# Two token blocks in the split feed-forward layers, with the third attention laid out in pieces between their units

**Profile.** How to read it: one execution, slowest core, us unless ns; L and a number is a source line. 1 busy time by engine, 2 the same in 40 slices (tenths; PEclk the granted TensorE clock), 3 DMA queues, 4 the chain that set the end, 5 groups by cost and what they waited for, 6 DMA issues and landing times.

```text
span 911.1 us, 15540 instructions
## 1 busy us (share of the span) xinstructions
PE 780.0 (86%) x5472; PEld 591.4 (65%) x5472; DVE 573.9 (63%) x1230; ACT 383.6 (42%) x738; POOL 242.1 (27%) x358
## 2 busy tenths in 40 slices
PE   4988768588999999999967884999673999899996
PEld 3666635356777777777754663788563996666764
DVE  4879433772566676666665788233786346388885
ACT  2453111246333333333352121343336423499995
POOL 5101510355222222222225125021420130033430
PEclk9989779689999999999986555899885558999999
DMA  9500000001111111111020000010000000011111
GB/s 368 179 2 1 1 1 0 1 1 36 35 36 51 52 35 52 40 47 52 17 58 23 2 1 0 13 35 23 1 1 1 5 14 12 1 35 35 37 33 47
DMA packets 10762, 31.46 MB, mean 35 GB/s; under 512 B 1432, under 2 KB 2608, under 8 KB 10104
## 3 DMA queue, kind: packets, MB, share of 16 engines
q1 hardware_dynamic: 10568, 29.72, 10.3%
q0 software_dynamic: 144, 1.05, 0.3%
HBM read 29.71 MB, written 1.05 MB: 34 GB/s over the span
## 4 chain that ended last, share of the span: by engine, by line
PE 61%; DVE 18%; ACT 12%; issue 6%; POOL 2%; DMA 1%; ACTq 1%; DVEq 0%; POOLq 0%
PE ps L491 57%; ACT kpair_r L983 3%; ACT act_s L1251 3%; DVE x L1357 3%; DVE xn L1279 2%; DVE st L1360 2%; DVE probs L1392 1%; DVE mx L1391 1%; ACT kpair L1207 1%; DMA x<-x_dram 1%; PE ps L505 1%; PE ps L534 1%; ACT vpair L983 1%; POOL mid_t L389 1%; DVE mv L1361 1%
## 5 line engine op out<-in xcount | busy, mean ns | idle before, releaser
L491 PE MATMUL ps<-qT_r,probs_r 128*128 128x512 f32 x640 | 185.2, 394 | 4.2 <-DVEq L1363 3.1
L491 PEld LDWEIGHTS ps<-qT_r,probs_r 128*128 128x128 f32 x640 | 120.9, 189 | 30.8 <-issue 3.2
L1080 ACT ACTIVATE act_s<-ps 128x512 f32<-128x512 f32 x72 | 43.0, 598 | 122.1 <-PE ps L491 122.1
L491 PE MATMUL ps<-probs_r 128*128 128x512 f32 x224 | 90.4, 444 | 2.4 <-DVE hid_h_r L1462 2.4
L1570 DVE TENSOR_TENSOR mid_t<-act_s,ps 128x512 f32<-128x512 f32 x56 | 38.5, 687 | 73.7 <-ACT act_s L1080 73.7
L346 POOL TENSOR_SCALAR ve<-mv 128x1 f32<-128x1 f32 x64 | 16.0, 250 | 206.7 <-DVE mv L1361 202.1
L491 PE MATMUL ps<-xn_r,probs_r 128*128 128x512 f32 x224 | 68.9, 389 | 0.0
L491 PE MATMUL ps<-kpair_r,probs_r 128*128 128x512 f32 x192 | 64.8, 446 | 1.5 <-DVE kpair_r L1771 1.5
L983 ACT ACTIVATE probs_r<-hid_h 128x512 fp32r<-128x512 f32 x56 | 35.4, 633 | 66.8 <-DVE hid_h L1578 66.8
L368 POOL TENSOR_TENSOR probs_r<-wring,probs_r 128x512 fp32r<-128x512 f32 x28 | 36.4, 1299 | 101.5 <-ACT probs_r L983 101.4
L491 PEld LDWEIGHTS ps<-vpair,probs 128*64 128x64 f32 x1024 | 51.1, 206 | 8.1 <-issue 7.2
(11 more groups left out here) (258 smaller groups left out, 1608.3 us busy)
## 6 DMA issues: line engine op xcount, KB each, us to landing
wring<-w_dram SPq DMA_DIRECT2D x28, 384.0 KB, 3.1
wring<-w_dram SPq DMA_DIRECT2D x24, 256.0 KB, 2.7
late<-late_dram SPq DMA_DIRECT2D x1, 5243.0 KB, 26.7
rows<-rows_dram SPq DMA_DIRECT2D x1, 1316.5 KB, 13.8
ctxT<-ctxT_dram SPq DMA_DIRECT2D x2, 512.0 KB, 8.9
x<-x_dram POOLq DMA_DIRECT2D x1, 1024.0 KB, 8.2
ctx<-ctx_dram SPq DMA_DIRECT2D x1, 1024.0 KB
out_dram<-x SPq DMA_DIRECT2D x8, 128.0 KB, 1.9
```

Of the source, the lines that this page charges most:

```text
L491: return pe.matmul(o, lhsT, rhs, start=start, stop=stop, skip_group_check=True)
L1080: nc.scalar.activation(sbuf_s[:, k % 2, :], ps[:, bank(k), :], ACT.Silu).then_inc(f["act"], 1)
```

**Old kernel.**

- median of 3 runs: 913.5 us (910.05 to 913.54)
- the profiled execution, its span: 913.01 us, 911.1 us
- TensorE matmul, weight load: 780.0 us (86%), 591.4 us (65%)
- VectorE: 573.9 us (63%)
- ScalarE: 383.6 us (42%)
- GpSimd: 242.1 us (27%)
- mean granted TensorE clock: 0.865
- chain that ended last: PE 61%, DVE 18%, ACT 12%, issue 6%

**Computes.**

```python
x = x + tanh(g_ffn[1]) * moe(layernorm(x))              # layer 3: silu(gate) * up * routing weight, then down
    # hidden 16*176 + 704 = 3520, padded to 28 chunks of 128
x = x + tanh(g_xattn[2]) * attention(layernorm(x), ctx) # layer 4: 16 heads of 16, masked softmax, values,
    # output projection, its own layernorm (gamma, beta) times a residual scale
x = x + tanh(g_ffn[2]) * ffn(layernorm(x))              # layer 5: silu(gate) * up, then down, hidden 1024 = 8 chunks
```

**Patch.** Layers 3 and 5 now go through all chunks for the first 512 tokens and then through all chunks again for the other 512. A unit has its own chunk, so a chunk is loaded and split twice: 56 loads and splits in layer 3 instead of 28, 16 in layer 5 instead of 8. Both layers share one set of slots and one sequence of units. The attention of layer 4 becomes 27 pieces for each block of 512 tokens: those of the first block stand one per unit beside the second 28 units of layer 3, those of the second block three per unit beside the first 8 units of layer 5. On TensorE each piece stands ahead of the down products of its unit. The cleaning has five steps instead of seven for a piece of 512 columns, three steps per unit during the first 28 units. Layer 4 uses `early` and parts of `late` as buffers, and its scores two banks instead of four.

```diff
# SyncE: the loads
-                with sp.Fori(1, chunks // 2) as i:
-                    for c in range(2):
...
-                            sp.wait_ge(f["up_lo"], i * 2 + (c - 1))
-                        if l == 3:
-                            sp.wait_ge(f["down_lo"], i * 2 + (c - 1))
-                        sp.dma_start(wring[:, c, 0:cols], w[bass.ds(i * 2 + c, 1)].rearrange("o p n -> (o p) n")
+            for n in range(FF[3]):
+                if n >= 2:
+                    sp.wait_ge(f3["up_lo"], n - 1)
+                    sp.wait_ge(f3["down_lo"], n - 1)
+                sp.dma_start(wring[:, n % 2, 0:W1COLS], w1_in[n % C1]).then_inc(f3[f"land{n % 2}"], 16)
+            for n in range(FF[5]):
...
+                    sp.wait_ge(f5["up_lo"], n - 1)
+                sp.dma_start(wring[:, n % 2, 0:W2COLS], w2_in[n % C2]).then_inc(f5[f"land{n % 2}"], 16)
# GpSimd: the low parts
+            up_lo(0)
+            down_lo(0)
+            up_lo(1)
+            for n in range(FF[3] + FF[5]):
+                l, u = chunk_of(n)
+                if l == 5 and u < C2:
+                    attention_4(1, 3 * u)
+                if n + 2 < FF[3] + FF[5]:
+                    up_lo(n + 2)
+                if l == 5 and u < C2:
+                    attention_4(1, 3 * u + 1)
+                if n + 1 < FF[3] + FF[5]:
+                    down_lo(n + 1)
...
+                elif l == 3:
+                    attention_4(0, n - C1)
+                elif u < C2:
+                    attention_4(1, 3 * u + 2)
# ScalarE: the high parts and the units
+            def split_unit_begin(l, n, bank):
...
+                nc.scalar.activation(sbuf_s[:, n % 2, :], ps[:, bank, :], ACT.Silu).then_inc(f["act"], 1)
+                if g + 2 < FF[3] + FF[5]:
+                    up_hi(g + 2)
+            def split_unit_down(l, n):
+                f, g = Fs[l], n + (FF[3] if l == 5 else 0)
+                if n >= 1:
+                    act.wait_ge(f["down"], n)
...
+                if g + 1 < FF[3] + FF[5]:
+                    down_hi(g + 1)
+            def split_unit_end(l, n):
                 f = Fs[l]
+                act.wait_ge(f["h"], n + 1)
+                copy(HH[:, n % 2, :], sbuf_h[:, n % 2, :]).then_inc(f["h_hi"], 1)
# TensorE: the order
+            def attention_4(h, s):
+
+                if s == 0:
+                    back_to_tokens(3, h)
+                elif s in (3, 4):
+                    layernorm_T_pair(4, 2 * h + s - 3)
+                elif s == 5:
+                    xT_ready(4, 4 * h + 4)
+                    projection_T(kc(L("wq2")), xT, h, 2 * h)
+                elif 7 <= s < 23:
+                    t, part = 4 * h + (s - 7) // 4, (s - 7) % 4
+                    if part == 0:
+                        scores_4(t)
+                    elif part == 1:
+                        pe.wait_ge(a["p_ready"], t + 1)
...
+                        pv(a, t, 2 * h, lambda n, b: PT[:, n % 4, n // 4, b * S:(b + 1) * S], Vp, 8, 34)
+                    elif part == 2:
+                        out_T(a, t, 2 * h + 1, oN4)
+                    else:
+                        out_projection(a, t, 2 * h + 1, L("wo2"), oT4)
+                elif s in (24, 25):
...
+                    layernorm_T_pair(5, 2 * h + s - 24)
...
-            run_units(FF[3], up_3, down_3)
-            back_to_tokens(3)
+            up_3(0)
+            for n in range(FF[3]):
+                if n + 1 < FF[3]:
+                    up_3(n + 1)
+                else:
+                    gate_5(0)
+                    linear_5(0)
+                if n >= C1:
+                    attention_4(0, n - C1)
+                down_T(3, n)
+            for n in range(C2):
+                attention_4(1, 3 * n)
+                if n + 1 < C2:
+                    gate_5(n + 1)
+                    linear_5(n + 1)
+                attention_4(1, 3 * n + 1)
+                attention_4(1, 3 * n + 2)
+                down_T(5, n)
# VectorE: one unit, and a block of attention beside it
+            for n in range(FF[3]):
+                unit_3(n)
+                if n >= C1:
+                    attention_4(0, n - C1)
+            for n in range(C2):
+                hidden_5(n)
+                attention_4(1, 3 * n)
+                attention_4(1, 3 * n + 1)
+                remainder(5, n)
+                attention_4(1, 3 * n + 2)
```

More of the change, by code:

```diff
@@ L60, with ln_tile, ln_pair @@
         ("fc2", D), ("up3", C3S * KC * P), ("down3", C3S * D)]
-PIECES = -(-B * 272 // HALF) + KC * TOK // HALF
-STEPS = 7
 LIFT = 64.0
+CLEAN = 5
+KEY_PIECES = KC * TOK // HALF
+PIECES = KEY_PIECES + -(-B * 272 // HALF)
+def ln_tile(l, t):
+    if l in (4, 5):
+        return 4 * NT + (t // 4) * NT + (l - 4) * (NT // 2) + t % 4
+    return l * NT + t
+def ln_pair(l, k):
+    return ln_tile(l, 2 * k) // 2
 def columns(pack):
@@ L212, in flamingo_kernel @@
         ident = E("ident")
+        P4 = early[:, 0:2048].rearrange("p (a n) -> p a n", a=2)
+        junk4, oN4, oT4 = (late[:, n * HALF:(n + 1) * HALF].rearrange("p (a n) -> p a n", a=2) for n in range(3))
+        cm = late[:, 3 * HALF:4 * HALF].bitcast(I32)
         w2h = kpair[:, 0:C2 * D]
         s3 = probs_r[:, :, :].rearrange("p a n -> p (a n)")
-        s5 = kpair_r[:, 4096:8192]
-        WH, WL, HH = ({l: r[:, a:b].rearrange("p (c n) -> p c n", c=2) for l, r in ((3, s3), (5, s5))}
+        WH, WL, HH = (s3[:, a:b].rearrange("p (c n) -> p c n", c=2)
                       for a, b in ((0, 2 * W1COLS), (2 * W1COLS, 4 * W1COLS), (4 * W1COLS, 4 * W1COLS + 2 * HALF)))
@@ new lines, in _ @@
+            sp.wait_ge(f5["up_lo"], FF[5])
+            for c in range(2):
+                sp.dma_start(wring[:, c, 0:2 * W3COLS], w3_in[c]).then_inc(f7[f"land{c}"], 16)
+            with sp.Fori(1, E3 // 4) as i:
+                for c in range(2):
+                    sp.wait_ge(f5["up_lo"], i * 2 + (FF[5] + c - 1))
+                    sp.wait_ge(f5["down_lo"], i * 2 + (FF[5] + c - 1))
+                    sp.dma_start(wring[:, c, 0:2 * W3COLS], w3_in[bass.ds(i * 2 + c, 1)].rearrange("o p n -> (o p) n")
+                                 ).then_inc(f7[f"land{c}"], 16)
@@ L360, in rms_0, with up_lo @@
                           A[0]["rms"])
[L362 to L382, removed]
+            def up_lo(g):
+                l, n = chunk_of(g)
+                pool.wait_ge(Fs[l]["up_hi"], n + 1)
+                pool.tensor_tensor(WL[:, n % 2, 0:W2COLS], wring[:, n % 2, 0:W2COLS], WH[:, n % 2, 0:W2COLS],
+                                   ALU.subtract).then_inc(Fs[l]["up_lo"], 1)
+                pool.wait_ge(Fs[l]["up_lo"], n + 1)
@@ new lines, in attention_4 @@
+            def attention_4(h, s):
+                a, t0 = A[4], 4 * h
+                if s in (2, 3):
+                    for t in (t0 + 2 * s - 4, t0 + 2 * s - 3):
+                        ln_rsqrt(4, t)
+                if s == 5:
+                    pool.wait_ge(ln_xn, ln_tile(4, t0 + 3) + 1)
+                    xs = x[:, t0:t0 + 4, :]
+                    pool.tensor_tensor(xs, xs, R("beta2").unsqueeze(1).to_broadcast([P, 4, D]), ALU.add).then_inc(a["beta"], 1)
+                for i in range(4):
+                    t = t0 + i
+                    if s == 11 + 4 * i:
+                        pool.wait_ge(a["dvar"], t + 1)
+                        ch.link(pool.tensor_scalar(ve[:, t:t + 1], mv[:, t, 1:2], rs[:, 1:2], 1e-5, ALU.mult, ALU.add))
+                        ch.link(pool.tensor_tensor(rstd[:, t:t + 1], ve[:, t:t + 1], mhalf[:, 0:1], ALU.pow))
+                        pool.tensor_tensor(rstd[:, t:t + 1], rstd[:, t:t + 1], rs[:, 0:1], ALU.mult).then_inc(a["drstd"], 1)
+                    if s == (13 + 4 * i if i < 3 else 24):
+                        ln_rsqrt(5, t)
@@ L393, in _ @@
             rms_0(NT)
[L394 to L457, removed]
-                            o = Vp[r, :, j, h, 0:16]
-                            pool.tensor_tensor(o, o, bias.unsqueeze(1).to_broadcast([S, B, 16]), ALU.add).then_inc(
-                                A[4]["v_bias"], 1)
-                        pool.wait_ge(A[4]["v_bias"], 8 * h + 10)
-                    split_weights(3, C1, first=False)
-                if l == 6:
-                    squares_6(k_tok, 0)
-                    squares_6(q_tok, NT)
@@ new lines, in _ @@
+            ln(1)
+            pool.wait_ge(s_late, 16)
+            pool.wait_ge(A[0]["sc_full"], 2 * NT)
+            src, dst = L("w2f"), w2h
+            for stage in range(3):
+                n = (1 << stage) * D
+                u = src.rearrange("p (a two n) -> p a two n", two=2, n=n)
+                v = dst.rearrange("p (a two n) -> p a two n", two=2, n=n)
+                for k, op in enumerate((ALU.add, ALU.subtract)):
+                    pool.tensor_tensor(v[:, :, k, :], u[:, :, 0, :], u[:, :, 1, :], op).then_inc(w2_bf, 1)
+                pool.wait_ge(w2_bf, 2 * stage + 2)
+                src, dst = dst, src
@@ new lines, in _ @@
+            for k in range(4):
```

(254 more changed lines are left out.)

462 lines of the change are left out of this document (192 added, 270 removed).

**Outcome.** Slower: a run takes 8.5% more time than it did.

The changed kernel takes 991.4 us, median of 4 runs (984.65 to 994.47), against 913.5 us: a ratio of 1.0853, 95% interval 1.0791 to 1.0915, so 8.5% slower. The profiled execution took 992.27 us, its span is 989.9 us, 78.8 us more than before.

A forecast was written before the change was run, and what follows sets the result against it. The prediction took layer 3 to be paced by a closed load loop of 6.05 us a unit, above TensorE's 4.27. Sum: 913.5 - 73 + 100 = 940 us; predicted 938 us, range 905 to 965.

The forecast's parts named there:

- the closed loop of the weight loads in layer 3: Layer 3: no two loads overlap, 6.05 us a unit, 1.78 above TensorE's 4.27, times 56: 100 us lost.
- the price of the second block of attention: Layer 4's second half beside eight units of layer 5: estimated at 35 us beyond its units.
- The first block of attention: Layer 4's first half, hidden beside layer 3: should cost nearly nothing.
- the expected gain: Attention stretch of layer 4, about 103 us, less 35: 68 us gained, and about 5 us at layer 5.
- the 5 us behind layer 5: Layer 5: about 5 us gained where half of its results return early.
- TensorE would be 70% busy, with its clock mostly high: Layer 3 under the load loop: TensorE 70% busy, its clock taken to stay mostly high.
- The strongest way to the other side: Layer 3: loads follow faster than read, TensorE still sets 4.27 us a unit, about 850 us; faster 0.14.

**Why the prediction missed.**

The direction was right, slower. The time, 938 us with a range of 905 to 965, was 53 us too low and the range missed. On spans the forecast sum was +27 us, the measured difference +78.8. The 52 us between them are 31 for the second block of attention, 18 for layer 3 and 6.5 before layer 3, less 4 that the gain was larger.

**What made the kernel slower: the closed loop of the weight loads in layer 3.** Every unit now loads its own chunk, and a load waits until GpSimd has split the down weights of the chunk before last, which GpSimd does only after the up weights of the last one. Load, high part, two low parts, next load: a unit of layer 3 takes 6.49 us where TensorE's 19 matmuls need 4.35. With the load cut in two, so that the up part no longer waits for the down part's split, the kernel took 922.4 instead of 991.4 us, with the same bytes and the same splits, and layer 3 was 69.4 us shorter.

The prediction had this mechanism, member by member. It gave 6.05 us a round, 1.78 us a unit above TensorE and 100 us in all, with nearly nothing for the attention pieces beside layer 3. Measured are 117.7 us more over 55 intervals, 2.14 each. Of these the loop is only what the cut load gave back, 69.4; the rest stood with the load cut too, 42.4 for the pieces and 5.9 in the first 28 units. The round itself was mis-sized by 0.23 us: the 28 units without pieces took 6.28. The main member is GpSimd's subtract on the 256 down columns: read as 0.74 us from the kernel before, it takes 1.07 in the loop. There it overlaps VectorE's subtract for the low part of the hidden values, which itself grew from 0.69 to 1.11 us; before, none of the 28 down splits met it. Loads between 2.9 and 4.0 us, where I put 3.0, add about 0.1, and shorter hand-overs take some back.

**The step that failed: the price of the second block of attention, estimated at 35 us beyond the eight units of layer 5 that it stands beside.** Those units and the block took 98.6 us where the units need 32.4 alone, so 66.2 us beyond. This is the largest error, 31 us, and no row stood behind the 35. Two things make it up.

- The last three of the block's 27 pieces do not fit beside the eight units. From the eighth unit to the ninth the kernel takes 24.5 us instead of 4.05: the last tile's residual and the norms go through VectorE and GpSimd, and TensorE is busy 12.0 of them. The prediction had no term for these 20 us.
- Up to the eighth unit, 74.1 us, TensorE is busy 61.2. Pieces and dense products stand in one line on it, and each piece waits for steps on VectorE, ScalarE and GpSimd that stand in lines of their own.

Over the whole stage TensorE is busy 73.2 us, 41 above the dense work, at a granted clock of 0.83, and idle 25. Loads have no part in it: with the load cut in two the stage took 99.4 us. Nor do ScalarE's table loads for the change between Exp and Silu, in the main: without them 3.1 us less. With most of the dense products left out it took 97.8 us, though at a clock of 0.59, so how much the lower clock and the dense work in line each add stays open.

**The first block of attention, which was to cost nearly nothing beside layer 3, came near that only because of the loop.** The 27 units with its pieces took 6.71 us each beside 6.28 for those without, 11.5 us in all. Once the loop was out of the way, the pieces' price came up: 159.9 us where 27 units took 117.5 before, 42.4 us. TensorE was busy 148.3 of them.

**Where the expected gain went.** The attention's own stretch between the layers is gone: 113.9 us became 6.6, 107.3 us against the 103 I had read from coarser windows, and the 5 us behind layer 5 came as forecast. But the two blocks cost 42.4 and 67.0 us beside the dense units, 109.4 in all, against 107.1 and 5.2 won in the kernel with the load cut in two. Of the 109.4 us, 72.2 are TensorE's own time on the pieces and 37.2 are its waits: before, TensorE was busy in all of the dense units' time (238.8 of 239.3 us in layer 3, 60.7 of 60.7 in layer 5), so nothing of the pieces' own time could hide there. So the interleaving as laid out pays for itself and no more, and that kernel stands 0.5% above the one before. In its own stretch the attention kept TensorE busy 81.5 us at a granted clock of 0.58; beside the dense units the 72.2 us ran at 0.97 and 0.83.

**That TensorE would be 70% busy, with its clock mostly high,** held in layer 3: busy 137.1 of 175.9 us (78%), clock 0.94.

**The strongest way to the other side** was that the loads follow one another faster than read, with about 850 us. No run comes near. Even with the loads off the path the time is 922 us, because of the blocks' 109 us.

**Not explained:** the first unit starts 6.5 us later than before (4.3 to 6.5 in all changed kernels). The clock of the first 150 us is 0.83 in the changed kernel's trace and 0.87 before; no run takes this apart.

**What to carry to other kernels.**

When a change makes a producer run twice as often, draw the loop from its buffer's release back to its next fill, and add up the members; slack that hid a serial loop of 6 us in a period of 8.7 is not there at 4.35. If one load serves two consumers that release it at different times, load it in two parts: here one more DMA per chunk was worth 70 us. And work woven between dense units that already keep TensorE busy costs its own time there, plus its waits: here 31 and 12 us with one piece to a unit, 41 and 26 us with three to a unit and three more left over behind the last. Count the pieces against the units before the estimate, and price the block from its chain and not from idle time elsewhere.

**What the runs showed of the hardware.**

GpSimd's and VectorE's two-input subtracts got longer where they meet. Down split on GpSimd and hidden remainder on VectorE, minimum, median and maximum in ns; before, then changed:

```profile
L372 POOL TENSOR_TENSOR probs_r<-wring,probs_r x28: 730/742/745, 203.3 to 454.4; 128x256 fp32r<-128x256 f32 x28
...
L1462 DVE TENSOR_TENSOR hid_h_r<-hid_h,probs_r x56: 691/693/897, 225.7 to 464.9; 128x512 fp32r<-128x512 f32 x56
```

```profile
L400 POOL TENSOR_TENSOR probs_r<-wring,probs_r x56: 728/1066/1213, 209.6 to 586.0; 128x256 fp32r<-128x256 f32 x56
...
L1556 DVE TENSOR_TENSOR hid_h_r<-hid_h,probs_r x72: 658/1106/1833, 233.5 to 722.7; 128x512 fp32r<-128x512 f32 x72
```

Both operations grew, GpSimd's by 0.32 and VectorE's by 0.41 us, at unchanged shapes. Before, none of the down splits overlaps VectorE's remainder in the trace; in the changed kernel nearly all do, and the few that do not have a median of 0.73 us. The Trainium skill, in "SBUF — State Buffer", section "SBUF: two separate sides", says that the port pair which the two engines share is an exclusive lock, and that the one who comes second waits for the whole instruction. The trace agrees with a wait: VectorE's remainder starts at 301.24 us, inside GpSimd's up split (300.52 to 301.80), and ends at 302.35; GpSimd's down split, started at 301.88, ends at 302.94. The remainder ends 0.55 us after the up split and the down split 0.59 us after the remainder, each about 0.15 us less than it takes alone (0.69 and 0.74), so all but that much of each came after the other's end.

A load of ScalarE's table took 1283 ns each time, 17 of them between Exp and Silu in the changed kernel where there were 3 before. With Silu in place of Exp, so that 16 fall away, the span was 4.8 us shorter, 0.3 us each. The Trainium skill, in "ScalarE: Activation LUTs", section "What ACT_TABLE_LOAD costs", gives the same 1283 ns and adds a drain of about 1380 ns. The trace does not show that drain: in the changed kernel an Exp ends at 624.45 us, the table load runs from 624.46 to 625.74, and the next Silu starts at 625.75, so this switch took 1.30 us. By the page's sum of 2.66 us, 16 switches would be worth up to an estimated 43 us, and the run gave 4.8.
